# Sixteen-head attention: contraction rows of the scores interleaved over partitions 0 to 95, with a fourth block of zeros

**Profile.** One profiled execution on the slowest core, in us unless ns is written; L12 is line 12 of the kernel. 1 busy time (PEld: TensorE's weight loads), 2 busy tenths in 40 slices (PEclk: granted clock), 3 DMA queues, 4 the chain that ended last, 5 costly groups with the idle time before them and its releaser, 6 DMA issues.

```text
span 828.7 us, 17912 instructions
## 1 busy us (share of the span) xinstructions
PE 759.7 (92%) x5345; PEld 534.0 (64%) x5345; DVE 496.5 (60%) x1825; ACT 413.8 (50%) x1023; POOL 444.3 (54%) x741
## 2 busy tenths in 40 slices
PE   4898989999999999988889999999999899689994
PEld 3787936666578687735555566666566454389994
DVE  4898364442222323242877888988898674466661
ACT  3575232222232323133256777877777677446662
POOL 5411405777572342435355576878678455455663
PEclk9899599999999999999988999999999999779998
DMA  9999999311102423123755544455554404312220
GB/s 247 204 237 187 189 187 176 117 52 52 46 18 73 125 83 113 37 67 82 144 103 101 104 105 105 111 118 106 117 109 94 80 16 166 108 40 62 55 58 14
DMA packets 102941, 87.13 MB, mean 105 GB/s; under 512 B 8157, under 2 KB 93360, under 8 KB 100700
## 3 DMA queue, kind: packets, MB, share of 16 engines
q1 hardware_dynamic: 96444, 74.62, 44.6%
q0 software_dynamic: 5600, 11.16, 4.4%
q10 hardware_dynamic: 816, 0.39, 0.2%
HBM read 43.67 MB, written 42.05 MB: 103 GB/s over the span
## 4 chain that ended last, share of the span: by engine, by line
PE 64%; POOL 11%; DVE 11%; issue 5%; DMA 4%; ACT 3%; POOLq 0%; SPq 0%; ACTq 0%; DVEq 0%
PE bank L1792 9%; PE bank L1793 8%; PE bank L1815 5%; PE bank L1976 5%; PE bank L1844 4%; PE bank L2061 4%; PE bank L2075 4%; POOL arena L843 4%; PE bank L1927 4%; PE bank L1955 4%; DMA arena<-arena 3%; PE bank L1868 2%; PE bank L1766 2%; DVE rt L1222 1%; POOL sorted_rows L855 1%
## 5 line engine op out<-in xcount | busy, mean ns | idle before, releaser
L1532 ACT ACTIVATE arena<-bank 128x512 f32<-128x512 f32 x256 | 151.4, 596 | 46.4 <-PE bank L1955 20.3
L1126 DVE TENSOR_TENSOR arena<-arena,bank 128x320 f32<-128x320 f32 (+1 forms) x112 | 64.1, 573 | 158.5 <-ACT arena L1502 158.4
L1502 ACT ACTIVATE arena<-bank 128x320 f32<-128x320 f32 (+1 forms) x112 | 56.5, 506 | 170.0 <-PE bank L1793 170.0
L1222 DVE CUSTOM_DVE_ANT_0 rt<-bank,alibi 128x256 f32<-128x256 f32 x288 | 109.4, 420 | 20.3 <-PE bank L1927 17.4
L1955 PE MATMUL bank<-arena 81*128 81x256 bf16 x512 | 105.2, 278 | 9.5 <-DMA arena<-arena 6.6
L1927 PE MATMUL bank<-arena 72*128 72x256 bf16 (+1 forms) x512 | 101.0, 279 | 4.9 <-DVE arena L1222 3.4
L1792 PE MATMUL bank<-arena 128*128 128x320 f32 (+1 forms) x224 | 98.4, 521 | 2.4 <-DVE arena L1126 2.4
L843 POOL TENSOR_TENSOR arena<-arena 128x234 f32<-128x234 f32 (+2 forms) x192 | 83.8, 469 | 25.5 <-ACT arena L1532 25.4
L1793 PE MATMUL bank<-arena 128*128 128x320 f32 (+1 forms) x224 | 94.4, 503 | 0.0
L1217 DVE TENSOR_REDUCE arena<-bank 128x2 f32<-128x512 f32 x112 | 76.4, 688 | 22.6 <-PE bank L1927 21.9
L719 POOL DMA_INDIRECT xg_rows<-arena,slot x64 | 61.8, 966 | 52.2 <-DVE slot L1084 33.0
(11 more groups left out here) (292 smaller groups left out, 1456.9 us busy)
## 6 DMA issues: line engine op xcount, KB each, us to landing
sorted_rows<-empty_row SPq DMA_DIRECT2D x1, 16896.0 KB
arena<-qk_parts SPq DMA_DIRECT2D x60, 192.0 KB
qk_parts<-arena SPq DMA_DIRECT2D x16, 384.0 KB, 2.8
back_rows<-empty_row SPq DMA_DIRECT2D x1, 4096.0 KB, 35.2
arena<-back_rows SPq DMA_DIRECT2D x16, 256.0 KB, 2.7
arena<-in_w SPq DMA_DIRECT2D x2, 2048.0 KB
arena<-qk_parts SPq DMA_DIRECT2D x30, 128.0 KB
xg_rows<-empty_row SPq DMA_DIRECT2D x1, 2600.0 KB, 24.3
```

The source lines that it names most:

```text
L1126: nc.vector.tensor_tensor(out, sil[:, k, 0:out.shape[1]], bank[4 + k][:, 0:out.shape[1]], ALU.mult).then_inc(hid_done, 1)
L1222: last = nc.vector.tensor_tensor_reduce(biased[n % 2 * QT + u], bank[n % 2][:, SEQ * u:SEQ * u + SEQ], alibi[:, h, P * (1 - u):P * (1 - u) ...
L1532: nc.scalar.activation(prT3[:, n % PR].rearrange("p k t -> p (k t)"), bank[2 + n % 2][:], ACT.Exp).then_inc(exp3_done, 1)
```

**Starting point.**

- median of three runs: 827.2 us (824.84 to 828.62)
- profiled execution: its own time: 830.42 us
- profiled execution: span: 828.7 us, mean granted clock 0.955
- busy: PE / PEld / DVE / ACT / POOL: 92% / 64% / 60% / 50% / 54%
- chain that ended last: PE 64%, POOL 11%, DVE 11%, issue 5%, DMA 4%, ACT 3%
- reads of `part_dram` into `qs` and `ks`: 192 KB x60, 128 KB x30, 64 KB x34 and smaller ones for half a batch

**Computes.**

```python
qkv = x @ in_proj_weight.T + in_proj_bias          # split into q, k, v with H = 16 heads, D = 8
rel = pos[:, None] - pos[None, :]
bias = jnp.minimum(rel[None] * slopes[:, None, None], 8.0)
scores = jnp.einsum('bhqd,bhkd->bhqk', q, k) * D ** (-0.5) + bias[None]
probs = jax.nn.softmax(scores, axis=-1)
out = jnp.einsum('bhqk,bhkd->bhqd', probs, v)
x = x + out.transpose(0, 2, 1, 3).reshape(B, S, C) @ out_proj_weight.T + out_proj_bias
```

**Change tried.** The rows of the nine pairs of parts are dealt out differently: block `i` of 24 rows, which stood on partitions 24i to 24i+23, now takes partitions i, i+4, i+8, ..., i+92. Partitions 3, 7, ..., 95 hold a fourth block of zeros in both `qs` and `ks`, filled once for each ring place from a zero tensor in DRAM. The bias rows and the maxima move from partitions 72 to 80 up to 96 to 104, so the contraction takes 96 or 102 rows in `score` (72 or 78 before) and 105 in `score_turned` (81 before).

```diff
-KROWS = PARTS * PARTS * HD
+COMBOS = PARTS * HD
+STEP = PARTS + 1
+KROWS = STEP * COMBOS
 LIN = KROWS
 MROW = LIN + 2 * PARTS
 KALL = MROW + PARTS
...
-ROWS_FIRST = 16 * (5 * RING - 3)
+ROWS_EACH = 7
+ROWS_FIRST = 16 * (ROWS_EACH * RING - 4)
...
+    zero_dram = nc.dram_tensor("zero_rows", (COMBOS * NH, SEQ), BF16).ap()
...
+        sp.dma_start(zero_dram.rearrange("(p n) t -> p n t", p=P),
+                     empty_row[:, 0:SEQ // 2].bitcast(BF16).unsqueeze(1).to_broadcast([P, COMBOS * NH // P, SEQ])).then_inc(zeros_in, 16)
...
                 for i in range(PARTS):
-                    sp.dma_start(qs[n * i:n * i + n, c % RING, lo:hi], rows[0][:, lo:hi]).then_inc(landed, 16)
-                    left = n - HD * i
-                    sp.dma_start(ks[n * i:n * i + left, c % RING, lo:hi], rows[1, HD * i:n][:, lo:hi]).then_inc(landed, 16)
+                    left = COMBOS - HD * i
+                    sp.dma_start(qs[i:KROWS:STEP, c % RING, lo:hi], rows[0][:, lo:hi]).then_inc(landed, 16)
+                    sp.dma_start(ks[i:STEP * left:STEP, c % RING, lo:hi], rows[1, HD * i:COMBOS][:, lo:hi]).then_inc(landed, 16)
                     if i:
-                        sp.dma_start(ks[n * i + left:n * i + n, c % RING, lo:hi], rows[1, 0:HD * i][:, lo:hi]).then_inc(landed, 16)
+                        sp.dma_start(ks[i + STEP * left:KROWS:STEP, c % RING, lo:hi], rows[1, 0:HD * i][:, lo:hi]).then_inc(landed, 16)
...
+        def zero_rows(sides, rings):
+            for dst in sides:
+                for r in rings:
+                    sp.dma_start(dst[PARTS:KROWS:STEP, r], zero_dram.rearrange("(p h) t -> p h t", p=COMBOS)).then_inc(rows_in, 16)
+
+        sp.wait_ge(zeros_in, 16)
         sp.wait_ge(rows_set, 1)
         sp.wait_ge(gu_mm, 8 * NGM)
...
+        zero_rows((ks, qs), range(2, RING - 1))
+        zero_rows((qs,), range(RING - 1, RING))
         constant_rows(key_rows + query_rows, range(2, RING - 1))
         constant_rows(query_rows, range(RING - 1, RING))
         sp.wait_ge(down_mm, NGM + E0)
+        zero_rows((ks, qs), range(2))
         constant_rows(key_rows + query_rows, range(2))
...
             if c + 2 == RING - 1:
                 sp.wait_ge(gu_mm, BEGUN + 2 * LATER)
+                zero_rows((ks,), (RING - 1,))
                 constant_rows(key_rows, (RING - 1,))
...
             if n == NH * (RING - 1):
-                pe.wait_ge(rows_in, 16 * 5 * RING + 128)
+                pe.wait_ge(rows_in, 16 * ROWS_EACH * RING + 128)
```

More of the change, by code:

```diff
@@ L436, in _build @@
     rows_in = sem("rows_in")
+    zeros_in = sem("zeros_in")
     max_split = sem("max_split")
@@ L571, in replicate @@
             rows = part_dram[c % 2].rearrange("w a (d h) t -> w (a d) h t", d=HD)
-            n = PARTS * HD
             for lo, hi in ((0, NH // 2), (NH // 2, NH)) if c == 0 else ((0, NH),):
```

**Estimate beforehand.** The prediction took TensorE to set the pace of the sixteen-head stage, busy for 146.04 of 150 us. From 827.2 us it took 4 us for the maxima's wait and added 0.3 us for the zeros: 823.5 us, range 816 to 829.5.

**After the run.** Change in run time: -1.0%.

The changed kernel takes 818.83 us (median, 818.18 to 820.6) against 827.68 us of the kernel before (median of four executions each); the ratio is 0.9895, 95% interval 0.9854 to 0.9936. The gain is 8.85 us, 1.1%. The profiled execution took 820.6 us; its span is 818.8 us, 9.9 us shorter than that of before.

A forecast was written before the change was run, and what follows sets the result against it.

The forecast's parts named there:

- More contraction rows cost nothing: Score and turned-score matmuls in the sixteen-head stage: contraction grows to 96, 102 or 105 rows, number and free sizes stay; counted nothing.
- The destination limits the copies: Copies of the three parts back from DRAM: 24 spread partitions instead of 24 neighbours make them up to a third shorter.
- busy for 0.73 to 0.95 of the time: DMA engines while one batch is copied: this busy share, yet only 131 GB/s late in the copy.
- Up to a third shorter: Copies of the three parts back from DRAM: most they were expected to shorten if the destination limits them.
- The step that failed: Turned scores' wait for the row maxima's DMA: 4 us gained, a little over half of TensorE's 6.6 us idle time.
- The zeros: Seven added DMAs of 192 KB and filling their source, issued mostly where the queue waits anyway: 0.3 us added.

**Why the prediction was right in direction and too small.**

**The main cause.** The small DMA that carries the row maxima to the turned scores was held up by the copies of a later batch, and TensorE, which sets the pace of the sixteen-head stage (busy for 146.04 of 150 us), stood still for it. In one batch the maxima were sent at 581.77 us and their packets moved only from 585.2 us, after the last packets of the copies. Spreading each copy over partitions 0 to 95 in steps of 4 shortened its packets from 450 to 258 ns, so that the copy is over earlier; in the same batch of the changed kernel the maxima were sent at 580.21 us and their packets moved from 581.8 us. TensorE's wait of 6.4 us in the steady part of the stage went to nothing, and that part took 226.8 instead of 235.0 us. With the interleave alone undone the kernel took 825.82 us beside 818.42 us for the changed one, and 827.23 us for the kernel before; on another chip it took 823.29 us against 827.04 us. With the old layout kept and only three of the eight copies held back until the maxima had landed, it took 821.67 us against 827.04 us, with 226.9 us for the steady part: the maxima's wait alone gives most of the gain.

**More contraction rows cost nothing.** The forecast counted nothing for the longer contraction, and this was right: 275 and 276 ns a matmul after, 278 and 279 ns before.

**The destination limits the copies.** The forecast of a gain hung on this, and it held. A packet took 450 ns with each block on 24 neighbouring partitions, 299 ns with steps of 3 and 258 ns with steps of 4, with the same source, the same 240 packets and the same bytes; with the neighbours and the slower pace of issue it still took 430 ns. The forecast read the DMA engines as busy for 0.73 to 0.95 of the time while a batch was copied; between 578 and 580 us it was 0.63, with 86 GB/s, which changes nothing in its sum. The Trainium skill, page "SBUF — State Buffer", section on the DMA port swizzle, says that partitions reach the DMA side through 16 ports, in groups of four neighbours, two groups to a port. By its map 24 neighbours lie on six ports with four rows on each, steps of 3 on ten ports with at most three, steps of 4 on all sixteen with at most two. The three measured packet times stand in that order; that the ports, and not another property of the addresses, are the reason is not shown by a run here.

**"Up to a third shorter".** This was the forecast for the copies. Their packets got 43% shorter. The copy as a whole, from first issue to the end of its traffic, shrank less, from about 10 us (575 to 585) to about 7.5 us (574.5 to 582). The likely reason, not shown by a run of its own, is that issuing its eight DMAs now takes some 5.5 us instead of 3. That pace cost nothing that could be measured: slowed to it, the kernel before took 827.39 us against 827.04 us.

**The step that failed: 4 us, with TensorE's idle time of 6.6 us as the ceiling.** For the shorter wait for the maxima the forecast took off 4 us, a little over half of the idle time that the page before shows for TensorE at this DMA, and held 6.6 us for the most that could be gained. The steady part of the stage got 8.2 us shorter, above that ceiling. Two things were missed. First, the wait did not shrink by half, it vanished: the pieces of 4 to 6 us for the maxima's DMA, of which five stood in the chain before, are no longer in it, and only the last batch's 2.3 us is left. In the five batches with a wait TensorE reached the turned scores 3.0 to 4.3 us after the maxima were sent (657.6 after 654.64 us at its longest wait), so a DMA that lands sooner costs nothing and one of 4 to 6 us costs all that is over: a threshold, not a proportion. Second, idle time is not the whole price of a wait. After the longest one, 3.05 us, the granted clock fell to 0.66 over the next 5 us and the same eight matmuls took 1.08 instead of 0.64 us, which is about 1.7 us more by an estimate from that clock. 6.4 us of waiting and 1.7 us behind it make 8.1 of the 8.2 us.

**The zeros.** The forecast allowed 0.3 us for seven more DMAs of 192 KB; the trace of the changed kernel has eight. With zeros and moved rows but no interleave the ratio to the kernel before was 0.9995 (0.9958 to 1.0031) on one chip and 0.9945 (0.9916 to 0.9975) on another, where most of what its span was shorter by lay outside the steady stage. They cost nothing that could be measured; why the two runs differ stays open.

**The chances.** The forecast gave 0.42 to faster by over 0.5%, 0.43 to within 0.5% and 0.15 to slower. 818.83 us lies inside the range of 816 to 829.5 us, 4.7 us under the forecast of 823.5 us; "within 0.5%" was given the highest chance by a little, and the kernel became 1.1% faster.

**What to carry to other kernels.**

When a small, urgent DMA waits behind a bulk copy, look at where the bulk copy lands: here a packet took 1.7 times as long on 24 neighbouring partitions as spread over 0 to 95, with the same bytes and packets. A stride in the destination gives that where the order of contraction rows does not matter; each DMA took twice as long to issue, which cost nothing here. Holding part of the bulk copy back until the urgent DMA has landed did nearly the same with one more wait. A wait on the engine that sets the pace can cost more than its length: here the clock fell after the longest one, of 3.05 us.

**What the runs showed of the hardware that was not expected.**

- A DMA whose SBUF side steps over partitions takes about 0.62 us to issue from SyncE's queue, with neighbouring partitions 0.31 to 0.35 us (medians); steps of 3 and steps of 4 do not differ (0.51 to 0.81 us each).
- A DMA of 24 KB that lands in 2.3 us alone took 4 to 6 us from its issue beside eight copies of 1.18 MB in all. In the batch whose maxima were sent at 581.77 us its packets moved from 585.2 to 586.4 us, after the last ones of the copies.
- TensorE's granted clock fell after one wait of 3.05 us and stood at its upper level again after about 3.4 us of work at the lower one; waits of 0.7 to 1.1 us elsewhere in the steady part left no mark in it. With the interleave undone it fell likewise after waits of 2.38 and 2.52 us.
